# Row products for the attention maxima in two row tiles of 64, with the row copies on two queues and another order of the units in a step

**Trace summary.** How to read it: one execution, slowest core, us unless ns; L and a number is a source line. 1 busy time by engine, 2 the same in 40 slices (tenths; PEclk the granted TensorE clock), 3 DMA queues, 4 the chain that set the end, 5 groups by cost and what they waited for, 6 DMA issues and landing times.

```text
span 330.7 us, 4383 instructions; the slowest of 8 cores (323.3 to 330.7 us)
## 1 busy us (share of the span) xinstructions
PE 307.3 (93%) x1562; PEld 143.9 (44%) x1562; DVE 209.2 (63%) x477; ACT 142.1 (43%) x262; POOL 58.2 (18%) x44
## 2 busy tenths in 40 slices
PE   8999899999997899699999999999999799998994
PEld 3344344445542233133434344433344368753784
DVE  0976716348559687467676778870014997859882
ACT  1404516153540055336565655466741446414560
POOL 0205999970210000000000000200003000110000
PEclk9899999999999699789999999999999999999999
DMA  6979800000052211200000000000000000000001
GB/s 159 321 276 251 259 1 0 2 1 0 15 116 62 57 40 42 56 1 0 4 0 4 1 1 2 1 0 3 0 2 2 0 2 0 2 0 1 2 25 39
DMA packets 5973, 14.45 MB, mean 44 GB/s; under 512 B 1520, under 2 KB 1520, under 8 KB 5952
## 3 DMA queue, kind: packets, MB, share of 16 engines
q1 hardware_dynamic: 5712, 13.32, 14.0%
q10 hardware_dynamic: 144, 0.66, 0.9%
q0 software_dynamic: 96, 0.20, 0.3%
HBM read 10.45 MB, written 0.52 MB: 33 GB/s over the span
## 4 chain that ended last, share of the span: by engine, by line
PE 69%; DVE 13%; issue 6%; ACT 4%; DMA 4%; SPq 3%; POOL 0%; DVEq 0%
PE banks L1195 9%; PE banks L1044 8%; PE banks L1032 8%; PE banks L1033 7%; PE banks L981 7%; PE banks L915 6%; PE banks L869 3%; DVE junk L615 3%; SPq L259 3%; PE banks L992 2%; DMA xs<-in_x 2%; PE banks L904 2%; DVE junk L534 2%; PE banks L876 2%; PE banks L1094 2%
## 5 line engine op out<-in xcount | busy, mean ns | idle before, releaser
L795 ACT ACTIVATE work<-banks 128x512 f32<-128x512 f32 x128 | 69.4, 595 | 70.1 <-PE banks L1033 70.0
L534 DVE CUSTOM_DVE_ANT_0 junk<-banks,noedge 128x1024 bf16<-128x1024 f32 x64 | 77.3, 1224 | 29.3 <-PE banks L981 27.7
L1032 PE MATMUL banks<-noedge_t,identb_s 128*128 128x512 bf16 x128 | 50.1, 391 | 0.0
L1033 PE MATMUL banks<-q_rows,k_rows 99*128 99x512 bf16 x128 | 49.8, 389 | 0.0
L316 POOL TENSOR_TENSOR rstd<-var,minus_half 128x4 f32<-128x4 f32 x8 | 8.2, 1024 | 204.3 <-DVE var L427 204.3
L981 PE MATMUL banks<-k_rows,q_rows 96*128 96x512 bf16 x128 | 39.8, 398 | 4.6 <-DMA k_rows<-kp 3.2
L1044 PE MATMUL banks<-work,vp 128*32 128x512 f32 x256 | 34.9, 618 | 0.0
L1195 PEld LDWEIGHTS banks<-wh,work 128*128 128x128 f32 x256 | 31.7, 191 | 5.9 <-ACT work L850 2.1
L1195 PE MATMUL banks<-wh,work 128*128 128x129 f32 x256 | 33.2, 278 | 0.4
L850 ACT ACTIVATE work<-work 128x512 f32<-128x512 f32 x32 | 19.9, 629 | 19.7 <-DVE work L643 16.5
L869 PE MATMUL banks<-edge 128*128 128x512 f16 x113 | 27.5, 389 | 0.5
(11 more groups left out here) (151 smaller groups left out, 363.8 us busy)
## 6 DMA issues: line engine op xcount, KB each, us to landing
stage<-in_adj SPq DMA_DIRECT2D x4, 512.0 KB, 10.2
k_rows<-in_adj SPq DMA_DIRECT2D x4, 512.0 KB, 15.0
stage<-in_adj_t SPq DMA_DIRECT2D x4, 512.0 KB, 6.7
k_rows<-in_adj_t SPq DMA_DIRECT2D x4, 512.0 KB, 12.4
q_rows<-qp SPq DMA_DIRECT2D x24, 64.0 KB, 2.4
k_rows<-kp SPq DMA_DIRECT2D x21, 64.0 KB, 2.3
gru_s<-in_gru_pack ACTq DMA_DIRECT2D x1, 643.0 KB, 8.0
xs<-in_x SPq DMA_DIRECT2D x2, 256.0 KB, 7.9
```

The costliest lines, as they stand in the source:

```text
L534: v.tensor_tensor_reduce(junk[:, n % 2, :], two_banks(bank), noedge[:, t, :], 1.0, LOWEST, ALU.add, ALU.max, rowmax[:, b, at:at + 1]).then ...
L795: a.activation(work[:, n % PROBS, :], psum[:, 4 + n % 3, :], ACT.Exp).then_inc(S["prob_ready"], 1)
L1032: mm(psum[:, 4 + n % 3, :], identb_s[:], noedge_t[:, kt, c], start=True, stop=False)
L1033: mm(psum[:, 4 + n % 3, :], k_rows[0:ROWS + PARTS, head, kt * P:(kt + 1) * P], q_rows[0:ROWS + PARTS, head, c], start=False, stop=True).th ...
```

**Starting point.**

| what | value |
| --- | --- |
| time, median of 3 runs | 332.89 us (330.78 to 332.9) |
| time of the profiled execution | 332.85 us |
| its span, slowest core (core 4) | 330.7 us |
| spans of the eight cores | 323.3 to 330.7 us |
| granted TensorE clock, core 4 | 0.974 (cores: 0.974 to 0.994) |
| TensorE busy | 307.3 us, 93% |
| VectorE busy | 209.2 us, 63% |
| ScalarE busy | 142.1 us, 43% |
| chain that ended last | PE 69%, DVE 13%, issue 6%, ACT 4%, DMA 4%, SyncE's queue 3% |

**Computes.**

```python
h = jnp.maximum(_layernorm(x, axis=-1), 0.0)
x = x + _L1_gnn_ref(h, adj, Wq, Wk, Wv, Wo, bo)

# in _L1_gnn_ref: h = 8 heads, d = 16
q = (node_features @ Wq).reshape(b, n, h, d).transpose(0, 2, 1, 3)
k = (node_features @ Wk).reshape(b, n, h, d).transpose(0, 2, 1, 3)
v = (node_features @ Wv).reshape(b, n, h, d).transpose(0, 2, 1, 3)
scores = jnp.einsum('bhqd,bhkd->bhqk', q, k) / jnp.sqrt(jnp.float32(d))
scores = jnp.where(adj[:, None, :, :] > 0, scores, jnp.float32(-1000000000.0))
w = jax.nn.softmax(scores, axis=-1)
ctx = jnp.einsum('bhqk,bhkd->bhqd', w, v)
return ctx.transpose(0, 2, 1, 3).reshape(b, n, h * d) @ Wo + bo
```

**Patch.** The row units use only the four largest products of parts (NEAR = 4), so that one contraction has 64 rows. A second copy of these rows lies on partitions 64 to 127 (`q_again`, and `k_again` for the second half of the keys alone, in memory that the stage before no longer uses). The two matmuls of a row unit, one for each half of the keys, then sit in the two row tiles of 64 of TensorE. The scores go on using all six products. The copies from `qp` are issued by SyncE and those from `kp` by GpSimd, ten for each pair and side instead of six, with the four near products first and semaphores of their own. Inside a step, all four score tiles come first, then the context product, then all units, where units stood between the score tiles before; the max unit comes first among them. The lead has two row units of the second block instead of four, the first four steps have three row units, and more filler matmuls (`keep_warm`) stand in the lead.

```diff
--- before.py
+++ after.py
@@ -22,12 +22,13 @@
 UNITS = 2 * TH
 BLOCK_STEPS = 4
 HEAD_STEPS = BLOCKS * BLOCK_STEPS
-LEAD_ROWS = 4
+LEAD_ROWS = 2
 TILES = 16
 
 
-Q_BLOCKS = (0, 0, 1, 0, 2, 1)
-K_BLOCKS = (0, 1, 0, 2, 0, 1)
+Q_BLOCKS = (0, 0, 1, 1, 0, 2)
+K_BLOCKS = (0, 1, 0, 1, 2, 0)
+NEAR = 4
 ROWS = HD * len(Q_BLOCKS)
 PARTS = 3
 SLOPE = 0.2
@@ -42,8 +43,8 @@
 
 NORM_FIRST = 3
 
-WARM_START, WARM_QKV, WARM_SCORES, WARM_NORM, WARM_HALF, WARM_MAXIMA = 21, 14, 4, 12, 10, 9
-WARM_STATE, WARM_BACK, WARM_ROWS, WARM_LEAD, WARM_FIRST_MAXIMA = 12, 13, 24, 2, 10
+WARM_START, WARM_QKV, WARM_SCORES, WARM_NORM, WARM_HALF, WARM_MAXIMA = 21, 14, 8, 12, 10, 9
+WARM_STATE, WARM_BACK, WARM_ROWS, WARM_LEAD, WARM_FIRST_MAXIMA = 12, 13, 24, 3, 18
 LEAD_FROM = 4
 
 WEXT = D + 3
@@ -122,6 +123,9 @@
         stage_tail = k_rows[:, :, :].rearrange("p h n -> p (h n)").bitcast(I32).rearrange("p (s n) -> p s n", n=N)
         stage_head = sb("stage", [P, STAGES // 2, N], I32)
         stage = [stage_head[:, k, :] for k in range(STAGES // 2)] + [stage_tail[:, k, :] for k in range(STAGES // 2)]
+        q_again = stage_head[:, :, :].rearrange("p s n -> p (s n)").bitcast(BF16).rearrange("p (h n) -> p h n", n=N)
+        k_again = edge01[:, 1:5, :].rearrange("p t n -> p (t n)").bitcast(BF16).rearrange("p (h n) -> p h n", n=HALF)
+        SECOND = HD * NEAR
         rowmax = sb("rowmax", [P, BLOCKS, UNITS])
         maxrest = sb("maxrest", [P, 2, UNITS])
         maxpart = sb("maxpart", [P, 2, PARTS * UNITS], BF16)
@@ -190,7 +194,7 @@
         names = ("chain var_ready rstd_ready norm_ready turned hT_ready "
                  "hs_ready hnat_ready hi_ready lo_ready agg_ready aggT_ready hn_ready r_ready "
                  "n_ready z_ready rT_ready zT_ready wT_ready t_ready nT_ready h_ready back_ready "
-                 "proj_ready part1_ready rest_ready part2_ready part3_ready keys0_in maxpart_ready maxrow_ready rowmax_done "
+                 "proj_ready part1_ready rest_ready part2_ready part3_ready maxpart_ready maxrow_ready rowmax_done "
                  "slot_ready slot_free v_psum v_ready score_ready prob_ready pv_done pair_saved "
                  "wh_psum wh_ready f2_ready f1_psum f1_ready fcol_saved alone_ready alone_saved "
                  "small less_one top_ready top_psum toprow_ready key_link keyparts_ready keys_psum keyrow_ready gscore_ready arg_ready gprob_ready "
@@ -199,7 +203,8 @@
         stage_in = [sem(f"stage_in{k}") for k in range(STAGES)]
         stage_used = [sem(f"stage_used{k}") for k in range(STAGES)]
         max_in = [sem(f"max_in{b}") for b in range(BLOCKS)]
-        rows_in = [sem(f"rows_in{hp}") for hp in range(PAIRS)]
+        near_in, far_in = [[[sem(f"{name}{'qk'[keys]}{hp}") for hp in range(PAIRS)] for keys in range(2)]
+                           for name in ("near", "far")]
 
         row_stream = [("row", b, i) for b in range(BLOCKS) for i in range(UNITS)]
         lead_uses = row_stream[:UNITS] + [("max", 0)] + row_stream[UNITS:UNITS + LEAD_ROWS]
@@ -210,10 +215,10 @@
             left = row_stream[UNITS + LEAD_ROWS:]
             steps, ended = [], None
             for g in range(HEAD_STEPS):
-                rows = [left.pop(0) for _ in range(min(len(left), 3 if g < 2 else 2))]
+                rows = [left.pop(0) for _ in range(min(len(left), 3 if g < 4 else 2))]
                 uses = list(rows)
                 if ended is not None:
-                    uses.insert(1, ("max", ended))
+                    uses.insert(0, ("max", ended))
                 ended = next((b for _, b, i in rows if i == UNITS - 1), None)
                 b, s = g // BLOCK_STEPS, g % BLOCK_STEPS
                 if b and s == 2:
@@ -248,16 +253,18 @@
         gru_loads = [(gru_s[:], gru_pack)]
         late_loads = [(late_s[:], late_pack), (fold_s, fold_pack)]
 
-        def rows_of(eng, hp, keys, parts, landed):
+        def rows_of(eng, hp, keys):
 
 
             blocks, src, dst = ((Q_BLOCKS, qp, q_rows), (K_BLOCKS, kp, k_rows))[keys]
-            for part in parts:
+            again, cols = ((q_again, slice(0, N)), (k_again, slice(HALF, N)))[keys]
+            heads, rows = slice(2 * hp, 2 * hp + 2), slice(2 * HD * hp, 2 * HD * (hp + 1))
+            for n, part in enumerate(blocks):
                 eng.wait_ge(S[("part1_ready", "part2_ready", "part3_ready")[part]], 2 * (keys + 1))
-                for n, p in enumerate(blocks):
-                    if p == part:
-                        eng.dma_start(dst[n * HD:(n + 1) * HD, 2 * hp:2 * hp + 2, :], src[2 * HD * hp:2 * HD * (hp + 1), part, :]
-                                      ).then_inc(landed, 16)
+                landed = (near_in if n < NEAR else far_in)[keys][hp]
+                eng.dma_start(dst[n * HD:(n + 1) * HD, heads, :], src[rows, part, :]).then_inc(landed, 16)
+                if n < NEAR:
+                    eng.dma_start(again[SECOND + n * HD:SECOND + (n + 1) * HD, heads, :], src[rows, part, cols]).then_inc(landed, 16)
 
         def stage_tiles_done(eng, upto):
 
@@ -281,10 +288,9 @@
             sp.dma_start(mask_s[:, :], nodemask).then_inc(S["mask_in"], 16)
 
 
-            rows_of(sp, 0, 0, range(PARTS), rows_in[0])
-            rows_of(sp, 0, 1, range(1, PARTS), rows_in[0])
-            for keys in range(2):
-                rows_of(sp, 1, keys, range(PARTS), rows_in[1])
+            stage_tiles_done(sp, 2 * T)
+            for hp in range(2):
+                rows_of(sp, hp, 0)
 
             for b in range(BLOCKS):
                 hp, c = b % PAIRS, halves[b // PAIRS]
@@ -293,8 +299,7 @@
                     sp.dma_start(q_rows[ROWS:ROWS + PARTS, 2 * hp + a, c],
                                  maxrow[a * PARTS * TH:(a + 1) * PARTS * TH, b % 2, :]).then_inc(max_in[b], 16)
                 if b + 2 < PAIRS:
-                    for keys in range(2):
-                        rows_of(sp, b + 2, keys, range(PARTS), rows_in[b + 2])
+                    rows_of(sp, b + 2, 0)
             for h in range(2):
                 sp.wait_ge(S["result_ready"], h + 1)
                 sp.dma_start(out[:, h * TH:(h + 1) * TH, :],
@@ -341,7 +346,8 @@
             pool.wait_ge(filled_s, filled)
 
             deviations(0, 1)
-            rows_of(pool, 0, 1, (0,), S["keys0_in"])
+            for hp in range(PAIRS):
+                rows_of(pool, hp, 1)
 
 
             for h in range(2):
@@ -973,13 +979,15 @@
                 if kind == "row":
                     _, b, i = use
                     head, t = b % PAIRS * 2 + i % 2, b // PAIRS * TH + i // 2
-                    if LEAD_FROM <= n < UNITS:
+                    if LEAD_FROM <= n < len(lead_uses):
                         keep_warm(WARM_LEAD, bank)
                     if b < PAIRS and i == 0:
-                        pe.wait_ge(rows_in[b], 16 * (len(Q_BLOCKS) + len(K_BLOCKS) - (0 if b else K_BLOCKS.count(0))))
-                    for h in range(2):
-                        last = mm(psum[:, bank + h, :], q_rows[0:ROWS, head, t * P:(t + 1) * P],
-                                  k_rows[0:ROWS, head, halves[h]], start=True, stop=True)
+                        for keys in range(2):
+                            pe.wait_ge(near_in[keys][b], 16 * 2 * NEAR)
+                    mm(psum[:, bank, :], q_rows[0:SECOND, head, t * P:(t + 1) * P],
+                       k_rows[0:SECOND, head, halves[0]], start=True, stop=True)
+                    last = mm(psum[:, bank + 1, :], q_again[SECOND:2 * SECOND, head, t * P:(t + 1) * P],
+                              k_again[SECOND:2 * SECOND, head, :], start=True, stop=True)
                 elif kind == "max":
                     if use[1] == 0:
                         keep_warm(WARM_FIRST_MAXIMA, bank)
@@ -1058,7 +1066,6 @@
             pe.wait_ge(S["v_ready"], 1)
             pe.wait_ge(consts_ready, CONSTS)
             pe.wait_ge(filled_s, FILLS)
-            pe.wait_ge(S["keys0_in"], 16 * K_BLOCKS.count(0))
             stage_tiles_done(pe, 2 * T)
             for use in lead_uses:
                 fill(use)
@@ -1067,15 +1074,13 @@
                 uses = [u for u in step_uses[g] if u[0] != "scale"]
                 if g % BLOCK_STEPS == 0:
                     pe.wait_ge(max_in[g // BLOCK_STEPS], 16 * 2)
-                scores(g, (0, 1))
-                for use in uses[:1]:
-                    fill(use)
-                scores(g, (2, 3))
-                for use in uses[1:2]:
-                    fill(use)
+                    if g // BLOCK_STEPS < PAIRS:
+                        for keys in range(2):
+                            pe.wait_ge(far_in[keys][g // BLOCK_STEPS], 16 * (len(Q_BLOCKS) - NEAR))
+                scores(g, range(4))
                 if g:
                     context(g - 1)
-                for use in uses[2:]:
+                for use in uses:
                     fill(use)
             context(HEAD_STEPS - 1)
```

**Estimate beforehand.** TensorE was taken to bound the attention steps. Steps losing 5.9 us in all against a start gaining about 5.5 left the kernel about where it stood; hidden stalls made it 1.9 us less, 331.0 us, range 325.0 to 335.5.

**After the run.** The changed kernel took 339.1 us (median of 4 runs, 336.85 to 340.7) where the kernel before took 332.77: a ratio of 1.02 with a 95% interval of 1.0129 to 1.027. It is slower, and the time lies outside the range of 325.0 to 335.5 us.

A forecast was written before the change was run, and what follows sets the result against it.

The forecast's parts named there:

- TensorE sets the pace there: Attention over the graph: TensorE takes 15.78 us for four steps, VectorE's eight row reductions need under 10 us.
- A row unit halves, 9.0 us less over 21 steps: Steps 4 to 24: two products abreast take half of 0.43 us, saving 0.43 us per step with two units.
- Picks, turns and projection wait for the first row's reduction: Units behind the context product: five picks and three others wait 10.4 us, maxima products and second rows 4.5 us.
- Some of the stalls should hide: Stalls of the new order: some hide behind the latency of the products, so 1.9 us less is likeliest.
- The start gains about 5.5 us: Start: two queues and fewer awaited products end 3.2 us of TensorE idle time and a clock loss of 1.8 us or more.
- The three-row steps and the warmer lead balance: Lead and first steps: the warmer lead gives back what the three-row steps lose waiting for slots.
- The strongest way to the other side: Steps: stalls all exposed and a little longer, clock falling in the new gaps, giving 337 us; no chance of its own given.

**Why the prediction was wrong.**

The main cause of the slower time is the new order of the units behind the context product, with only two slots: TensorE waited 14.8 us for VectorE where it had waited 1.5. With the units put back between the score tiles and all else left changed, the kernel took 325.79 us instead of 339.1; with the new order alone put into the kernel before, it took 338.7 instead of 332.5. A second cause is a start 3.2 us later, for want of the key copies.

Point by point:

- *TensorE sets the pace there.* Right. Four steps took 15.78 us with eight reductions of 1.22 us, and whatever stopped TensorE in a step lengthened it.
- *A row unit halves, 9.0 us less over 21 steps.* Right in kind, too large. A unit abreast takes 0.22 us only behind another such unit; the full product that follows takes 0.32 us instead of 0.22. A step with two units saves 0.33 us, from 3.71 with the order changed alone to 3.38, or 6.9 us in 21 steps. The changed kernel with both products in one row tile took 6.6 us longer from the first to the last scores on the same core, core 2, with one stretch of lower clock in both. In the old order, between the score tiles, the gain is smaller still: 0.48 us in four steps. The Trainium skill, page "TensorE: Matmul & The Clock Gate", section "Why this matters for your kernels", says that small-K products in distinct row groups run concurrently, with starts at most 4 ns apart; the trace agrees in kind, with starts up to 10 ns apart.
- *Picks, turns and projection wait for the first row's reduction, 1.3 us each, eight times; maxima 0.9 us each, five times; 14.9 us.* The mechanism was right and the sizes a little large. Seven of the eight waited 1.1 us and one 0.8, 8.5 us in all, and with those eight moved ahead of the context product the kernel took 330.03 us, 9.1 less. A maxima unit waited 0.3 us and the second row behind it 0.15 more.
- *Some of the stalls should hide, hence 1.9 us less.* This step failed. The prediction's own sum came out at about zero, and the discount on it had no row behind it. Nothing was hidden: with the units put back between the score tiles 14 us of waits went, and 13.3 us of time with them. The page "TensorEngine Tiling (Array Packing)" of the Trainium skill, section "PSUM Bottleneck", warns that tiling speeds up TensorE and not the evacuation of PSUM; here the reduction stayed at 1.22 us, and by making the second unit 0.2 us shorter the row tiles made each wait 0.2 us longer (0.9 with the products one after the other, 1.1 abreast).
- *The start gains about 5.5 us: no wait for the last pair's keys, and the clock it cost.* This step failed too. The wait did go, 2.8 us (the 3.2 us taken for it were two waits, the other 0.4 in the lead), but no second queue was needed for most of it: the new order alone, with the copies as before, cut it to at most 0.9 us. The clock loss beside it was read from the slowest core, 4: on core 5 the clock was 1.00 from 130 to 150 us in spite of a wait of 2.6 us, and from its first scores to the context product of step 11 it took 52.1 us before and 53.3 after; on core 4 it was 56.0 and 53.2. So the largest gain fell to the cores with the dip.
- *Nothing was set down for the start of the lead.* Missed: from the projections to the first row product it took 11.1 us before and 14.3 after. The first pair's keys came as eight copies instead of six, and those of far parts and of the next pair were issued at once behind them on two queues, and the last needed copy landed 4.8 us after its issue. With the later copies held back it landed in 2.6 us and the stretch took 11.9. The lead, with more filler and two row units less, returned 0.7 us of it on core 0, 1.7 on core 4 and 0.1 on core 5.
- *The three-row steps and the warmer lead balance.* Not so on any core looked at. The four third rows waited 1.1 us each (4.4 us), more than the 0.1 to 1.7 us by which the lead was shorter.
- *The strongest way to the other side: stalls fully exposed, clock falling in the gaps, 337 us.* This came nearest, at 339.1 us. The stalls were exposed, though a little shorter than set down, and the late start was no part of it. The clock did fall in places (0.91 from 170 to 190 us on core 0, 1.00 before), but it had fallen before too, and on a core without a dip in either kernel the steps still took 5.9 us more.

**What to carry to other kernels.**

When a product is made shorter, look at who must empty its bank: with two slots taken in turn, a unit right behind two others waits for nearly a whole reduction (1.1 of 1.22 us here), and the place for it is behind work that needs no slot. A sum that comes out at zero should not be improved by waits that "should hide": put each wait at its full length unless a row shows what covers it. A product in row tiles should stand beside others of its kind, as a lone one among full products gained nothing here. Copies that are needed first should have nothing queued right behind them, and a gain read from the slowest core's clock should be checked on a core that kept its clock.

**What the runs showed of the hardware.**

- Row tiles are not free to enter and leave. Pair to pair takes 0.22 us, but full product to pair 0.32 and pair to full product 0.32. In the timelines the weight load then starts together with its product, where between full products it starts 0.22 us ahead. Two row products in a row behind the context product thus gained 0.33 us, one beside the context product 0.11, and one between full products 0.01; behind the context product a product of either kind takes 0.32 us. That the exposed load is the cause was read from the trace, not tried.
- Two queues together loaded the DMA engines close to full. Changed kernel, core 0, 97 to 113 us (busy by engine, PEclk, DMA share, GB/s):

```profile
97.00:113.00 16.00, 15.95 (x66) 5.05 (x63) 12.54 (x25) 0.00 (x0) 11.20 (x23) 0.82 0.89 127
```

A share of 0.89 moves only 127 GB/s with these copies of 32 to 64 KB, and the median time to landing of the key copies is 5.6 us where it was 2.3.
- A shorter wait ahead of the lead brought its clock back: in the changed kernel TensorE stood 3.4 to 3.8 us for the first keys on the eight cores, and the mean clock from 97 to 113 us was 0.79 to 0.91. With the later copies held back it stood 1.1 to 1.3 us, and the mean was 1.00 on seven cores and 0.91 on one. In the kernel before it stood 0.4 us there and 1.9 us in the middle of the lead, for the cut of the maxima, and the mean was 0.82 to 0.89.
- The clock of a core does not follow from the schedule alone: after a wait for the same copy, cores 0, 3 and 4 of the kernel before had a mean of 0.83 from 130 to 150 us, cores 2 and 5 had 1.00.
